# A fifth slot for stacked keys and queries, values packed in 17 columns a head, and shift rows issued by GpSimd

## Chip, cores and metric

One Trainium2 chip, all 8 of its cores, one launch. Each core has the five engines TensorE (PE, its weight loads PEld), VectorE (DVE), ScalarE (ACT), GpSimd (POOL) and SyncE (SP). The metric is the device time of the slowest core in microseconds.

## The reference, cut to what matters

Two transformer layers on x of 2 x 1024 x 512. Layer 0 attends over the head dimension of each token and adds a routed low-rank feed-forward; it is done by 160 us and isn't touched by the change. Layer 1's attention is where the change lies:

```python
xn = _layernorm(x)
q, k, v = proj(wq), proj(wk), proj(wv)          # 32 heads of 16
q, k = _apply_rope(q, sin, cos), _apply_rope(k, sin, cos)
scores = einsum('bnth,bnsh->bnts', q, k) / sqrt(16)
attn = softmax(where(causal, scores, -inf))
out = einsum('bnts,bnsh->bnth', attn, v) @ wo.T
x = x + out + routed_low_rank(xn)
```

## The kernel before, in words

Four cores share a sequence. A core computes keys and values of all 1024 tokens (8 blocks of 128) and the queries of 2 of these blocks, 256 in all. The attention then runs over 8 groups (u) of 4 heads (HG).

For more than bf16's precision each query and key is split into three bf16 parts, which are written to DRAM (`kparts`, `qparts`) and loaded again stacked: 96 rows hold the products of parts that are wanted, so that one matmul gives the scores. A group's stacked queries (`q_stk`, 96 rows of 4 x 256) and keys (`k_stk`, 96 rows of 4 x 1024) lie in one of NSTK = 4 slots, slot u % 4. Slots 1 to 3 share their place with weights of the first layer, slot 0 has a place of its own.

A group has these steps; `attention_plan()` (L114) puts those of all groups into one list, PLAN, and each engine works through its own entries in that order:

- S(u, n), 12 of them: a first pass of the scores, 128 queries by 512 keys (L719). VectorE takes the row maximum of each (L1378, L1380).
- SHIFT(u): VectorE makes the negative maxima (L1384 to L1389), TensorE transposes them (L725), VectorE copies them to `shift_t` (L1396), and SyncE issues two transfers (L385) that put them as rows 96 and 97 into the group's `q_stk`; these rows meet rows of ones in `k_stk` (L471), so that the second pass of the scores has the maximum taken off already.
- X(u, kb), kb = 0 to 7: the second pass, transposed, 128 keys by up to 256 queries for 4 heads (L747), with the causal mask added in six of the eight (L753). ScalarE takes the exponential into `probs` (L1065). For kb = 0 and 4, whose keys are the core's own blocks, GpSimd then sets the upper triangle to zero (the diagonal select, L535).
- PV(u, kb): probabilities by values (L767), in pairs, two to three X behind. It waits for the exponential, and for kb = 0 and 4 for GpSimd's select (semaphore `sel_r`). The weights that it loads are 32 columns of `vpad`: 16 values of the head, a one (its result is the sum of the row), and 15 zeros.
- OUT(u): ScalarE reads the result out (L1070), TensorE turns it, VectorE divides.

The first 24 S pieces (EARLY) are taken ahead of the plan. S pieces of later groups are spread between the X. GpSimd's queue in the attention holds the selects and, in group 2, four subtractions for the low part of wo (L541); ScalarE makes its high part in group 1 (L1080) from `wo_raw`, behind a wait for its transfer.

SyncE issues nearly all transfers, in order. For the attention these are: the first halves of groups 0 to 3, then in the loop over PLAN at each SHIFT a wait for VectorE's copy, the two shift rows, and for u = 0 and 1 the second half of the keys of group u + 2; behind SHIFT 1 the 1024 KB of `wo_raw` (L422); and at each X(u, 7) with u < 4 `load_again(u + 4)` (L374): a wait for that X and six transfers, three of queries (L363) and three of keys (L370). `first_in` counts them, and S(u, 0) waits for it.

`vpad` is set on GpSimd by two memsets with a wait between them (L496, L498), at 6 us; ScalarE copies each block's values into it (L949).

Of the kernel before, what the change touches and what calls it, by code (L numbers as in the profile page):

```python
# [23 lines left out]
P = 128  # L24
# [22 lines left out]
HG = 4  # L47
# [10 lines left out]
OW = 32  # L58
NSTK = 4
HALF = SEQ // 2  # L60
# [53 lines left out]
def attention_plan():  # L114
    ahead = [("S", u, n) for qt in range(NQT) for u in range(NSTK) for n in range(qt * HG, (qt + 1) * HG)][:EARLY]


    queue = [("S", u, n) for u in range(GROUPS) for n in range(len(PIECES)) if ("S", u, n) not in ahead]
    for u in range(GROUPS):
        at = queue.index(("S", u, len(PIECES) - 1)) + 1  # L120
        queue.insert(min(at + (2 if u else 0), len(queue)), ("SHIFT", u))
    start, queue = queue[:START], queue[START:]
    plan, given, rate = ahead + start, 0, len(queue) / ((GROUPS - 1) * T - T // 2)
    project = [("PROJ", i, n) for i in range(NQT) for n in range(1 + 3 * DONE_C)]
    for x in range(GROUPS * T):
        u, kb = divmod(x, T)
        plan.append(("X", u, kb))
        if x > PROJECT_AT[-1]:
            more = min(len(project), -(-len(project) // (GROUPS * T - x)))
            plan, project = plan + project[:more], project[more:]  # L130
        if x % 2 and x >= LAG:
            plan += [("PV", *divmod(x - n, T)) for n in (LAG, LAG - 1)]
        if kb == LAG and u:
            plan.append(("OUT", u - 1))

        while given < min(len(queue), rate * (x + 1)) and x >= (queue[given][1] - NSTK + 1) * T + 2:
            plan.append(queue[given])
# [31 lines left out]
def build(nc, x_d, wq0_d, w0r_d, biases_d, wff_d, lb0_d, wq_d, wk_d, wv_d, wo_d, w1m_d, lb1_d,  # L169
          cos_d, sin_d, mask_d, out_d):  # L170
    ctx = ExitStack()
    with ctx:
        def sb(name, shape, dt=F32):
            return ctx.enter_context(nc.sbuf_tensor(name, shape, dt))
# [9 lines left out]
        xs = sb("xs", [P, T, EMB])  # L184
        vpad = sb("vpad", [P, T, HEADS, OW])
        w1m = sb("w1m", [P, CH, R1 + NEXP])
# [66 lines left out]
        with ExitStack() as later:  # L253
            late_stk = [(later.enter_context(nc.sbuf_tensor(f"q_stk{n}", [P, HG, QS], BF16)),
                         later.enter_context(nc.sbuf_tensor(f"k_stk{n}", [P, HG, SEQ], BF16))) for n in range(1, NSTK)]
            later.enter_context(nc.sbuf_tensor("unused", [P, 2 * CH * (W0 + EMB) - (NSTK - 1) * HG * (QS + SEQ) // 2], F32))
            wo_raw = later.enter_context(nc.sbuf_tensor("wo_raw", [P, CH, EMB], F32))
# [13 lines left out]
        stair_f = sb("stair_f", [P, HALF])  # L271
        q_stk = [q_stk0] + [q for q, _ in late_stk]
        k_stk = [k_stk0] + [k for _, k in late_stk]

# [31 lines left out]
        first_in = [sem(f"first_in{n}") for n in range(NSTK)]  # L306
        tile1_in = [sem(f"tile1_in{n}") for n in range(NSTK)]
        second_in = [sem(f"second_in{n}") for n in range(NSTK)]
        shift_in = [sem(f"shift_in{n}") for n in range(NSTK)]
# [7 lines left out]
        def _(sp):  # L317
# [55 lines left out]

            def load_again(u):  # L374

                sp.wait_ge(S["x_full"], X_AT[("X", u - NSTK, T - 1)] + 1)
                load_queries(u, 0, QS, first_in[u % NSTK])
                load_keys(u, 0, SEQ, first_in[u % NSTK])

            def shift_rows(u):  # L380

                slot = u % NSTK
                sp.wait_ge(S["s_read"], S_AT[("SHIFT", u)] + 1)
                for n in range(2):
                    sp.dma_start(q_stk[slot][KR + n:KR + n + 1, :, :].rearrange("p h s -> p (h s)"),  # L385
                                 shift_t[slot][n * HG * NQT:(n + 1) * HG * NQT, :]).then_inc(shift_in[slot], 16)

# [6 lines left out]
            for n in range(len(JOBS)):  # L394
                write_parts(n)
                if n == JOBS.index((T // 2 - 1, "k")):
                    written(n - 1, n)
                    sp.wait_ge(S["wq_r"], 1)
                    sp.wait_ge(S["wq_done"], CH)
                    for u in range(NSTK):  # L400
                        if u == 1:
                            sp.wait_ge(S["p2_full"], T)
                        load_queries(u, 0, P, first_in[u])
                        load_keys(u, 0, HALF, first_in[u])
# [5 lines left out]
            for u in range(SECOND_EARLY):  # L410
                load_keys(u, HALF, SEQ, second_in[u])
            for u in range(SECOND_EARLY, NSTK):
                load_queries(u, P, QS, tile1_in[u])
            for e in PLAN:
                if e[0] == "SHIFT":
                    shift_rows(e[1])
                    u = SECOND_EARLY + e[1]
                    if u < NSTK:
                        load_keys(u, HALF, SEQ, second_in[u])
                    if e[1] == 1:  # L420
                        sp.wait_ge(S["v_full"], T)
                        sp.dma_start(wo_raw[:, :, :], wo_d.rearrange(rows, p=P)).then_inc(S["wo_in"], 16)  # L422
                elif e[0] == "X" and e[2] == T - 1 and e[1] + NSTK < GROUPS:
                    load_again(e[1] + NSTK)
            for i in range(NQT):
# [6 lines left out]
        def _(pool):  # L432
# [62 lines left out]
            rstd_of(0, 1)  # L495
            g.memset(vpad[:, :, :, HD:], 0.0).then_inc(S["ones_r"], 1)  # L496
            pool.wait_ge(S["ones_r"], 1)
            g.memset(vpad[:, :, :, HD:HD + 1], 1.0).then_inc(S["ones_r"], 1)  # L498
            rstd_of(1, 1)
# [28 lines left out]

            for n, e in enumerate(e for e in PLAN if e[0] == "X"):
                kb = e[2]  # L530
                if kb in OWN:
# [13 lines left out]
        def _(pe):  # L545
# [163 lines left out]
            def score_piece(u, n):  # L709

                h, qt, kh = PIECES[n]
                if n == 0:
                    pe.wait_ge(first_in[u % NSTK], (u // NSTK + 1) * 16 * 2 * NPARTS)
                elif u < NSTK and n == HG:
                    pe.wait_ge(tile1_in[u], 16 * NPARTS)
                elif u < NSTK and n == SECOND:
                    pe.wait_ge(second_in[u], 16 * NPARTS)
# [40 lines left out]
            def weighted(u, kb):  # L758
# [125 lines left out]
        def _(act):  # L884
# [637 lines left out]
```

## Time and profile before

| what | value |
|---|---|
| time, median of 3 runs | 273.47 us (273.01 to 276.62) |
| the profiled execution's own time | 273.82 us |
| its span on the slowest core, core 1 | 272.1 us |
| spans of the 8 cores | 267.5 to 272.1 us |
| busy share: PE, PEld, DVE, ACT, POOL | 85%, 57%, 74%, 47%, 42% |
| DMA | 23.29 MB, all but 0.29 MB through SyncE's queue |

The span runs from the first to the last instruction of a core. The profile shows instructions with their line, the tiles that they write and read, and what ended an engine's idle time before them.

### The profile page before, as it was taken

To read this page: it belongs to the slowest core of one execution; us is meant where nothing else is said; L and a number is where in the kernel's file an instruction comes from. 1 tells how busy PE (TensorE), PEld (TensorE's weight loads), DVE (VectorE), ACT (ScalarE), POOL (GpSimd) and SP (SyncE) were. 2 spreads that over 40 slices of the span, in tenths; PEclk is the share of its full clock that TensorE was granted. 3 is DMA by queue.
4 is the path that set the end of the run, shared out by engine and by line. 5 is a ranking of instruction groups with operands and counts; after the bars stand their busy time and mean duration, and the time that the engine had idled before them with its cause. 6 is when DMAs were issued, how large, how long until landed. Compare 5 with 4: busy or idle time off the path is not lost.

```text
span 272.1 us, 4756 instructions; the slowest of 8 cores (267.5 to 272.1 us)
## 1 busy us (share of the span) xinstructions
PE 232.4 (85%) x1629; PEld 155.0 (57%) x1629; DVE 200.8 (74%) x492; ACT 128.4 (47%) x239; POOL 113.7 (42%) x102
## 2 busy tenths in 40 slices
PE   0567897999999999999886985689597999999974
PEld 0334675787767878788654631145354666667542
DVE  2666689899999989699898497767558588883101
ACT  2477364834557272713353530045565456765320
POOL 4426394794777889986405300001108001101000
PEclk9997797999999999999999995559979799999997
DMA  6996065500212102033374346338506635000002
GB/s 162 310 269 206 0 212 102 154 0 1 60 29 47 40 5 55 0 74 60 86 137 111 65 98 137 51 71 229 117 27 123 113 71 113 0 3 3 0 2 77
DMA packets 32357, 23.29 MB, mean 86 GB/s; under 512 B 23245, under 2 KB 26829, under 8 KB 31950
## 3 DMA queue, kind: packets, MB, share of 16 engines
q1 hardware_dynamic: 32334, 23.00, 35.2%
q8 instruction: 13, 0.21, 0.4%
q14 instruction: 10, 0.08, 0.1%
HBM read 18.50 MB, written 4.46 MB: 84 GB/s over the span
## 4 chain that ended last, share of the span: by engine, by line
PE 55%; DMA 14%; DVE 14%; issue 6%; ACT 5%; SPq 4%; POOL 0%; DVEq 0%; ACTq 0%
PE ps L557 20%; PE ps L767 7%; PE ps L719 6%; DMA k_stk<-kparts 6%; PE ps L747 6%; PE ps L563 3%; DMA raws<-in_wk 3%; DMA raw<-in_w0r 3%; PE ps L569 3%; PE ps L664 2%; DVE ps L1143 2%; PE ps L807 2%; ACT ps L937 1%; SPq L370 1%; DMA kparts<-part 1%
## 5 line engine op out<-in xcount | busy, mean ns | idle before, releaser
L1065 ACT ACTIVATE probs<-ps 128x1024 f32<-128x1024 f32 (+3 forms) x64 | 43.7, 710 | 53.9 <-PE ps L747 34.7
L1378 DVE CUSTOM_DVE_ANT_0 masked<-ps,stair 128x512 bf16<-128x512 f32 x64 | 41.6, 687 | 16.3 <-PE ps L719 16.1
L535 POOL TENSOR_SCALAR_AFFINE_SELECT probs<-probs 128x512 f32<-128x512 f32 x16 | 10.2, 635 | 90.9 <-ACT probs L1065 90.9
L719 PE MATMUL ps<-k_stk,q_stk 96*128 96x512 bf16 x96 | 39.2, 441 | 9.3 <-DMA k_stk<-kparts 7.5
L481 POOL TENSOR_TENSOR prod_qk<-qkv 128x1024 f32<-128x1024 f32 x16 | 38.0, 2386 | 4.3 <-DVE ps L1161 3.2
L492 POOL TENSOR_TENSOR prod_av<-pe,qkv 128x1024 f32<-128x1024 f32 x15 | 35.7, 2398 | 9.2 <-ACT pe L956 9.2
L747 PE MATMUL ps<-q_stk,k_stk 98*128 98x256 bf16 (+5 forms) x256 | 32.8, 245 | 0.8 <-DMA q_stk<-shift_t 0.8
L747 PEld LDWEIGHTS ps<-q_stk,k_stk 98*128 98x128 bf16 x256 | 21.3, 103 | 11.9 <-issue 3.2
L767 PE MATMUL ps<-probs,vpad 128*32 128x256 f32 (+5 forms) x512 | 25.1, 317 | 0.0
L452 POOL TENSOR_TENSOR rstd<-vare,neg_half 128x1 f32<-128x1 f32 x16 | 8.8, 550 | 36.6 <-DVE vare L1107 33.5
L719 PEld LDWEIGHTS ps<-k_stk,q_stk 96*128 96x128 bf16 x96 | 8.9, 102 | 25.7 <-DMA k_stk<-kparts 8.3
L931 ACT CAST part<-ps 128x512 bf16<-128x512 f32 x30 | 17.5, 585 | 11.4 <-PE ps L569 6.0
L1380 DVE TENSOR_REDUCE pmx<-ps 128x1 f32<-128x512 f32 x32 | 20.4, 682 | 3.4 <-PE ps L719 3.4
L563 PE MATMUL ps<-ident,xn 128*128 128x128 f32 x64 | 10.9, 297 | 12.2 <-ACT xn L921 9.7
L1161 DVE TENSOR_REDUCE ps<-prod_qk 128x128 f32<-128x1024 f32 x16 | 19.4, 1211 | 1.9 <-POOL prod_qk L481 1.9
L1143 DVE TENSOR_REDUCE ps<-prod_av 128x64 f32<-128x1024 f32 x16 | 19.1, 1217 | 0.1
L753 PE MATMUL ps<-identb,stair 128*128 128x88 bf16 x96 | 18.3, 211 | 0.0
L921 ACT ACTIVATE xn<-xs,nmr,rstd 128x512 f32<-128x512 f32 x16 | 13.1, 816 | 9.4 <-POOL nmr L454 9.4
L563 PEld LDWEIGHTS ps<-ident,xn 128*128 128x128 f32 x64 | 7.9, 150 | 16.3 <-issue 10.4
L557 PE MATMUL ps<-wff_hi,xn_hi 128*128 128x512 f32 x32 | 14.6, 455 | 2.3 <-DMA lb<-in_lb 1.6
L767 PEld LDWEIGHTS ps<-probs,vpad 128*32 128x32 f32 x512 | 12.6, 112 | 6.6 <-issue 1.4
L557 PE MATMUL ps<-w_lo,xn_hi 128*128 128x452 f32 x32 | 14.9, 465 | 0.0
(169 smaller groups left out, 510.7 us busy)
## 6 DMA issues: line engine op xcount, KB each, us to landing
kparts<-part SPq DMA_DIRECT2D x16, 192.0 KB, 3.4
xs<-in_x SPq DMA_DIRECT2D x8, 256.0 KB, 5.8
k_stk<-kparts SPq DMA_DIRECT2D x8, 192.0 KB, 3.9
k_stk<-kparts SPq DMA_DIRECT2D x12, 128.0 KB, 4.0
k_stk<-kparts SPq DMA_DIRECT2D x4, 384.0 KB, 5.4
raws<-in_wq SPq DMA_DIRECT2D x4, 256.0 KB, 4.9
raws<-in_wff SPq DMA_DIRECT2D x4, 256.0 KB, 8.6
raws<-in_wk SPq DMA_DIRECT2D x1, 1024.0 KB, 9.1
```

What stands on the lines that cost most here:

```text
L481: g.tensor_tensor(prod_qk[:, d:d + h], q[:, d:d + h].unsqueeze(2).broadcast_to([P, h, HD, HKV]), k.unsqueeze(1).broadcast_to([P, h, HD, HK ...
L492: g.tensor_tensor(prod_av[:, d:d + h], pe0[:, d:d + h].unsqueeze(2).broadcast_to([P, h, HKV, HD]), val.unsqueeze(1).broadcast_to([P, h, HK ...
L557: last = te.matmul(bank, xt[a][:, c, :], w[k][:, c, 0:n], start=(i == 0), stop=(stop and i == len(pairs) - 1))
L563: last = te.matmul(bank[:, c * P:(c + 1) * P], src[:, c * P:(c + 1) * P], ident[:, :], start=(c == 0), stop=(c == CH - 1), is_transpose=True)
L719: te.matmul(bank, q_stk[u % NSTK][0:KR, h, qt * P:(qt + 1) * P], k_stk[u % NSTK][0:KR, h, kh * HALF:(kh + 1) * HALF], start=True, stop=Tru ...
L747: last = te.matmul(view[:, b, j * 256 + q0:(j + 1) * 256], k_stk[slot][0:KR + 2, 2 * b + j, kb * P:(kb + 1) * P], q_stk[slot][0:KR + 2, 2 ...
L767: last = te.matmul(po[j * OW:(j + 1) * OW, q0:QS], vpad[:, kb, u * HG + j, :], probs[:, n % P_RING, j, q0:QS], start=(kb == 0), stop=(kb = ...
L1065: sc.activation(probs[:, n % P_RING, :, q0:QS], src, ACT.Exp, scale=SM_SCALE).then_inc(S["x_read"], 1)
L1143: v.tensor_reduce(att_p[:, d:d + h], prod_av[:, d:d + h], AX.X, ALU.add).then_inc(S["att_r"], 1)
L1161: v.tensor_reduce(sc_p[:, d:d + h], prod_qk[:, d:d + h], AX.X, ALU.add).then_inc(S["sc_r"], 1)
L1378: v.tensor_tensor_reduce(masked[:, k % 2, :], src, stair[:, :], 1.0, -3.0e38, ALU.add, ALU.max, col).then_inc(S["s_read"], 1)
L1380: v.tensor_reduce(col, src, AX.X, ALU.max).then_inc(S["s_read"], 1)
```

## The change

NSTK becomes 5, and a new constant FIRST = 4 takes the place of NSTK where the plan, the first halves and the early loads are meant. The fifth slot, q_stk4 and k_stk4, gets 10 KB a partition of its own. `load_again` becomes `load_whole`, with a wait only for groups that reuse a slot; group 4's load is issued behind SHIFT 1, ahead of `wo_raw`. `vpad` holds 17 columns a head, 16 values and a one, and 15 columns of zeros behind the last head, so it takes 17.9 KB a partition in place of 32; PV's weights are still 32 columns and now reach into the heads behind. The two memsets no longer overlap, and the wait between them goes. The shift rows are issued by GpSimd, in the loop over PLAN in which it also does its selects; SyncE keeps its wait at each SHIFT. A fifth memset of ones rows is added.

```diff
 OW = 32
-NSTK = 4
+VW = HD + 1
+NSTK, FIRST = 5, 4
...
-        vpad = sb("vpad", [P, T, HEADS, OW])
+        vpad = sb("vpad", [P, T, HEADS * VW + OW - VW])
...
-        q_stk = [q_stk0] + [q for q, _ in late_stk]
+        q_stk = [q_stk0] + [q for q, _ in late_stk] + [sb("q_stk4", [P, HG, QS], BF16)]
...
-            def load_again(u):
-                sp.wait_ge(S["x_full"], X_AT[("X", u - NSTK, T - 1)] + 1)
+            def load_whole(u):
+                if u >= NSTK:
+                    sp.wait_ge(S["x_full"], X_AT[("X", u - NSTK, T - 1)] + 1)
                 load_queries(u, 0, QS, first_in[u % NSTK])
                 load_keys(u, 0, SEQ, first_in[u % NSTK])
...
             for e in PLAN:
                 if e[0] == "SHIFT":
-                    shift_rows(e[1])
+                    sp.wait_ge(S["s_read"], S_AT[("SHIFT", e[1])] + 1)
                     u = SECOND_EARLY + e[1]
-                    if u < NSTK:
+                    if u < FIRST:
                         load_keys(u, HALF, SEQ, second_in[u])
                     if e[1] == 1:
+                        for u in range(FIRST, NSTK):
+                            load_whole(u)
                         sp.wait_ge(S["v_full"], T)
                         sp.dma_start(wo_raw[:, :, :], wo_d.rearrange(rows, p=P)).then_inc(S["wo_in"], 16)
                 elif e[0] == "X" and e[2] == T - 1 and e[1] + NSTK < GROUPS:
-                    load_again(e[1] + NSTK)
+                    load_whole(e[1] + NSTK)
...
-            g.memset(vpad[:, :, :, HD:], 0.0).then_inc(S["ones_r"], 1)
-            pool.wait_ge(S["ones_r"], 1)
-            g.memset(vpad[:, :, :, HD:HD + 1], 1.0).then_inc(S["ones_r"], 1)
+            g.memset(vpad[:, :, HEADS * VW:], 0.0).then_inc(S["ones_r"], 1)
+            g.memset(vpad[:, :, 0:HEADS * VW].rearrange("p t (h w) -> p t h w", w=VW)[:, :, :, HD:], 1.0).then_inc(S["ones_r"], 1)
...
-            for n, e in enumerate(e for e in PLAN if e[0] == "X"):
-                kb = e[2]
+            def shift_rows(u):
+                slot = u % NSTK
+                pool.wait_ge(S["s_read"], S_AT[("SHIFT", u)] + 1)
+                for n in range(2):
+                    g.dma_start(q_stk[slot][KR + n:KR + n + 1, :, :].rearrange("p h s -> p (h s)"),
+                                shift_t[slot][n * HG * NQT:(n + 1) * HG * NQT, :]).then_inc(shift_in[slot], 16)
+
+            for e in PLAN:
+                if e[0] == "SHIFT":
+                    shift_rows(e[1])
+                if e[0] != "X":
+                    continue
+                n, kb = X_AT[e], e[2]
                 if kb in OWN:
...
-                    last = te.matmul(po[j * OW:(j + 1) * OW, q0:QS], vpad[:, kb, u * HG + j, :], probs[:, n % P_RING, j, q0:QS],
+                    last = te.matmul(po[j * OW:(j + 1) * OW, q0:QS], vpad[:, kb, (u * HG + j) * VW:(u * HG + j) * VW + OW], probs[:, n % P_RING, j, q0:QS],
...
-                sc.copy(vpad[:, t, :, 0:HD], b_v.rearrange("p (h d) -> p h d", d=HD)).then_inc(S["v_r"], 1)
+                sc.copy(vpad[:, t, 0:HEADS * VW].rearrange("p (h w) -> p h w", w=VW)[:, :, 0:HD], b_v.rearrange("p (h d) -> p h d", d=HD)).then_inc(S["v_r"], 1)
```

## Rows read from the trace of the kernel before

**Rows 1.** Spans and mean granted TensorE clock of the cores.

```profile
core 1: 272.1 us, clock 0.925
core 2: 272.0 us, clock 0.925
```

**Rows 2.** Waits of TensorE, core 2, 160 to 272: total us, times, longest.

```profile
PE ps L719 <- DMA k_stk<-kparts: 4.8, 3, 2.1
```

**Rows 3.** The same waits on core 1.

```profile
PE ps L719 <- DMA k_stk<-kparts: 7.5, 3, 2.9
```

**Rows 4.** Timeline of TensorE, core 2: start, us, line, operation [idle before, releaser].

```profile
199.31 0.39 PE L719 MATMUL ps<-k_stk,q_stk 96*128 96x512 bf16 x1 [2.15 <-DMA k_stk<-kparts]
...
212.19 0.39 PE L719 MATMUL ps<-k_stk,q_stk 96*128 96x512 bf16 x1 [0.60 <-DMA k_stk<-kparts]
```

**Rows 5.** Table by stage, core 2: stretch, length, busy us by engine, PEclk, DMA.

```profile
193.18:205.91 12.73, 10.58 (x140) 6.56 (x139) 7.82 (x25) 7.80 (x14) 1.27 (x2) 0.87 0.34 68
205.91:215.49 9.58, 8.95 (x122) 5.42 (x123) 8.26 (x23) 5.60 (x10) 6.21 (x6) 1.00 0.54 118
215.49:250.43 34.94, 34.23 (x491) 22.16 (x485) 26.54 (x83) 22.14 (x37) 5.09 (x8) 1.00 0.25 54
```

**Rows 6.** Timeline of SyncE's queue, core 2, 178 to 194 us.

```profile
178.07 1.46 SPq L385 DMA_DIRECT2D q_stk<-shift_t  x2
...
183.40 1.41 SPq L385 DMA_DIRECT2D q_stk<-shift_t  x2
...
186.77 0.58 SPq L422 DMA_DIRECT2D wo_raw<-in_wo  x1
190.78 1.28 SPq L363 DMA_DIRECT2D q_stk<-qparts  x3
192.10 1.91 SPq L370 DMA_DIRECT2D k_stk<-kparts  x3
```

**Rows 7.** The page's DMA issues, core 1: last number is us to landing.

```profile
wo_raw<-in_wo SPq DMA_DIRECT2D x1, 1024.0 KB, 6.2
```

**Rows 8.** Timeline of ScalarE, core 2: the first of four wo copies.

```profile
197.70 0.61 ACT L1080 CAST wo_hi<-wo_raw 128x512 fp32r<-128x512 f32 x1
```

**Rows 9.** Table by stretch, core 2: last numbers PEclk, DMA share, GB/s.

```profile
184.40:190.00 5.60, 5.60 (x62) 3.25 (x60) 3.28 (x9) 3.25 (x5) 0.64 (x1) 0.80 0.58 142
190.00:197.00 7.00, 6.79 (x97) 4.38 (x95) 5.43 (x17) 4.46 (x7) 0.64 (x1) 1.00 0.83 222
```

**Rows 10.** Chain that ended last, core 2, behind SHIFT 0: start, us, what.

```profile
178.86 2.15 DMA q_stk<-shift_t
```

**Rows 11.** Timeline of GpSimd, core 1, from 6 us.

```profile
6.08 3.51 POOL L496 MEMSET vpad<- 128x4096 f32 x1
9.65 0.55 POOL L498 MEMSET vpad<- 128x256 f32 x1
```

**Rows 12.** Timeline of GpSimd, core 2, from 148 us.

```profile
148.88 5.69 POOL L471 MEMSET k_stk<- 2x2048 f32 x3 [0.29 <-POOL nmr L454]
...
183.37 0.64 POOL L535 TENSOR_SCALAR_AFFINE_SELECT probs<-probs 128x512 f32<-128x512 f32 x1 [28.80 <-ACT probs L1065]
```

**Rows 13.** Timeline of VectorE, core 2: copies of SHIFT 2, 4 and 6.

```profile
192.35 0.20 DVE L1396 COPY shift_t<-ps 16x128 bf16<-16x128 bf16 x1
...
214.74 0.21 DVE L1396 COPY shift_t<-ps 16x128 bf16<-16x128 bf16 x1
...
236.28 0.20 DVE L1396 COPY shift_t<-ps 16x128 bf16<-16x128 bf16 x1
```

**Rows 14.** Timeline of TensorE, core 2: PV pairs from (1,0), (3,0), (5,4), (5,6).

```profile
195.07 1.07 PE L767 MATMUL ps<-probs,vpad 128*32 128x256 f32 x16
...
217.07 1.07 PE L767 MATMUL ps<-probs,vpad 128*32 128x256 f32 x16
...
239.02 0.65 PE L767 MATMUL ps<-probs,vpad 128*32 128x128 f32 x16
...
241.09 0.43 PE L767 MATMUL ps<-probs,vpad 128*32 128x86 f32 x16
```

More of the change, by code:

```diff
@@ L114, in attention_plan @@
 def attention_plan():
-    ahead = [("S", u, n) for qt in range(NQT) for u in range(NSTK) for n in range(qt * HG, (qt + 1) * HG)][:EARLY]
+    ahead = [("S", u, n) for qt in range(NQT) for u in range(FIRST) for n in range(qt * HG, (qt + 1) * HG)][:EARLY]
     queue = [("S", u, n) for u in range(GROUPS) for n in range(len(PIECES)) if ("S", u, n) not in ahead]
@@ L134, in attention_plan @@
             plan.append(("OUT", u - 1))
-        while given < min(len(queue), rate * (x + 1)) and x >= (queue[given][1] - NSTK + 1) * T + 2:
+        while given < min(len(queue), rate * (x + 1)) and x >= (queue[given][1] - FIRST + 1) * T + 2:
             plan.append(queue[given])
@@ L151 @@
 DONE_C = CH - 1
-EARLY, START = NSTK * HG + 2 * HG, 10
+EARLY, START = FIRST * HG + 2 * HG, 10
 PLAN = attention_plan()
@@ L254, in build @@
             late_stk = [(later.enter_context(nc.sbuf_tensor(f"q_stk{n}", [P, HG, QS], BF16)),
-                         later.enter_context(nc.sbuf_tensor(f"k_stk{n}", [P, HG, SEQ], BF16))) for n in range(1, NSTK)]
-            later.enter_context(nc.sbuf_tensor("unused", [P, 2 * CH * (W0 + EMB) - (NSTK - 1) * HG * (QS + SEQ) // 2], F32))
+                         later.enter_context(nc.sbuf_tensor(f"k_stk{n}", [P, HG, SEQ], BF16))) for n in range(1, FIRST)]
+            later.enter_context(nc.sbuf_tensor("unused", [P, 2 * CH * (W0 + EMB) - (FIRST - 1) * HG * (QS + SEQ) // 2], F32))
             wo_raw = later.enter_context(nc.sbuf_tensor("wo_raw", [P, CH, EMB], F32))
@@ L271, in build @@
         stair_f = sb("stair_f", [P, HALF])
-        q_stk = [q_stk0] + [q for q, _ in late_stk]
-        k_stk = [k_stk0] + [k for _, k in late_stk]
+        q_stk = [q_stk0] + [q for q, _ in late_stk] + [sb("q_stk4", [P, HG, QS], BF16)]
+        k_stk = [k_stk0] + [k for _, k in late_stk] + [sb("k_stk4", [P, HG, SEQ], BF16)]
         ps = ctx.enter_context(nc.psum_tensor("ps", [P, 8, 512], F32))
@@ L306, in build @@
         first_in = [sem(f"first_in{n}") for n in range(NSTK)]
-        tile1_in = [sem(f"tile1_in{n}") for n in range(NSTK)]
-        second_in = [sem(f"second_in{n}") for n in range(NSTK)]
+        tile1_in = [sem(f"tile1_in{n}") for n in range(FIRST)]
+        second_in = [sem(f"second_in{n}") for n in range(FIRST)]
         shift_in = [sem(f"shift_in{n}") for n in range(NSTK)]
@@ L372, in load_keys @@
                     at += n * HD
-            def load_again(u):
-                sp.wait_ge(S["x_full"], X_AT[("X", u - NSTK, T - 1)] + 1)
+            def load_whole(u):
+                if u >= NSTK:
+                    sp.wait_ge(S["x_full"], X_AT[("X", u - NSTK, T - 1)] + 1)
                 load_queries(u, 0, QS, first_in[u % NSTK])
                 load_keys(u, 0, SEQ, first_in[u % NSTK])
[L380 to L386, printed above, removed]
             def written(*jobs):
@@ L399, in _ @@
                     sp.wait_ge(S["wq_done"], CH)
-                    for u in range(NSTK):
+                    for u in range(FIRST):
                         if u == 1:
@@ L411, in _ @@
                 load_keys(u, HALF, SEQ, second_in[u])
-            for u in range(SECOND_EARLY, NSTK):
+            for u in range(SECOND_EARLY, FIRST):
                 load_queries(u, P, QS, tile1_in[u])
@@ L713, in score_piece @@
                     pe.wait_ge(first_in[u % NSTK], (u // NSTK + 1) * 16 * 2 * NPARTS)
-                elif u < NSTK and n == HG:
+                elif u < FIRST and n == HG:
                     pe.wait_ge(tile1_in[u], 16 * NPARTS)
-                elif u < NSTK and n == SECOND:
+                elif u < FIRST and n == SECOND:
                     pe.wait_ge(second_in[u], 16 * NPARTS)
```

## The prediction

> **What bounds the kernel now.** I read the spans of the cores first, because the time is that of the slowest: cores 1 and 2 end within 0.1 us of each other [rows 1]. Then I asked, from 160 us on, where the attention runs, what TensorE waits for. On core 2 the largest entry is the arrival of stacked keys, 4.8 us in three waits; on core 1 it is 7.5 us [rows 2, 3]. The first of the three is the second half of group 1's keys, which the change doesn't touch. The other two stand in core 2's PE timeline: 2.15 us before the piece at 199.31 us and 0.60 us before the one at 212.19 us [rows 4]. By the plan these are the first score pieces of groups 4 and 5, the first groups that reuse a slot: their load may start only when the last X of the group four earlier has read the slot.
>
> The table by stage gives the price better than the waits do [rows 5]. Its cuts are the starts of the diagonal selects of X(1,0), X(2,0), X(3,0) and X(7,0), so the last row is four whole groups: 34.94 / 4 = 8.74 us a group, TensorE busy for 34.23 of it at a clock of 1.00, that is at the level of 2.4 GHz. There TensorE bounds the kernel. The group with the first stall takes 12.73 us at a mean clock of 0.87: after the 2.15 us in which TensorE did nothing, part of the group ran at the level of 1.2 GHz. The next group takes 9.58 us. So the two stalls and the slow stretch cost core 2 (12.73 - 8.74) + (9.58 - 8.74) = 4.83 us.
>
> **The fifth slot.** Groups 4 to 7 now go to slots 4, 0, 1 and 2. Group 4 needs no free slot and is issued behind SHIFT 1; groups 5, 6 and 7 are released by X(0,7), X(1,7), X(2,7), a whole group of work earlier than now. The plan, and so the order on TensorE, ScalarE and VectorE, stays as it is, since EARLY and the pacing use FIRST = 4. In the kernel before, group 4's six transfers take SyncE 1.28 + 1.91 = 3.2 us from 190.78 us, and TensorE goes on at 199.31 us [rows 4, 6]. Now they start right behind the keys of group 3, at the place of the transfer of wo, 186.77 us [rows 6], less the 1.4 us of shift rows that leave SyncE: at least 4 us earlier against a wait of 2.15 us, so the wait goes. For group 5 a whole group earlier covers 0.60 us many times over.
>
> What is late next is wo_raw, which now goes out behind group 4. Before, it is issued at 186.77 us, lands 6.2 us later at about 193.0 [rows 6, 7], and ScalarE first reads it at 197.70 us [rows 8]: 4.7 us to spare. Ahead of it come 192 KB of queries and 768 KB of keys (96 rows of 4 x 256 and of 4 x 1024 bf16), 983 thousand bytes; at the 222 GB/s that the DMA engines moved from 190 to 197 us that is 4.4 us, at the 142 GB/s of the stretch before it 6.9 us [rows 9]. With 1.4 us won from the shift rows, 1.7 us remain at the first rate, and 0.8 us are missing at the second. I take nothing, and keep 0.8 for the range. ScalarE's four wo copies of 0.61 us [rows 8] were covered by the stall; in its window ScalarE is busy 7.80 of 12.73 us [rows 5]. That fits into 8.74, but the copies all fall in the second half of the group, 2.44 us beside four exponentials, so I take 0.5 us. First group: 12.73 to 9.24, a gain of 3.49; second: 9.58 to 8.74, a gain of 0.84. Together 4.33 us.
>
> **Shift rows from GpSimd.** Sixteen issues leave SyncE's queue and enter GpSimd's; the bytes are the same. SyncE still waits for each SHIFT. Only the first pair is on the path: SHIFT 0's copy ends, SyncE issues two transfers in 1.46 us from 178.07 us (1.41 us for the second pair), and 2.15 us of DMA lead to X(0,0) [rows 6, 10]. GpSimd's price for an issue is in no row. Its nearest rows are a small memset of 0.55 us [rows 11] and the memset of two partitions of k_stk, 5.69 / 3 = 1.90 us [rows 12]; I take 1.0 us, nearer to the small one because a shift row too is little data. Then the first pair costs 2 x 1.0 - 1.46 = 0.54 us more (from -0.36 to +2.34). Landing I leave at the 2.15 us of [rows 10]. The Trainium skill, page "DMA: Bandwidth & Descriptors", section "Specifications", puts the first byte at about 1 us for a transfer issued by GpSimd and about 0.6 us for one issued by SyncE; no row here shows a GpSimd transfer, and by an estimate from that page the sum would come out 0.4 us higher, 270.7.
>
> In GpSimd's queue the wait for SHIFT and its two issues stand ahead of the next diagonal select, and TensorE's PV waits for that select. The room for the pair is the start of that PV, less the select's 0.64 us [rows 12], less the end of VectorE's shift copy [rows 13, 14]. SHIFT 2: 195.07 - 0.64 - 192.55 = 1.88 us. SHIFT 4: 217.07 - 0.64 - 214.95 = 1.48. SHIFT 6: 239.02 - 0.64 - 236.48 = 1.90. The others have more, and SHIFT 0 finds GpSimd idle for 28.80 us [rows 12]. A pair of 2.0 us overruns them by 0.12 + 0.52 + 0.10 = 0.74 us; at 0.55 us an issue by nothing, at 1.90 us by 1.92 + 2.32 + 1.90 = 6.14 us. The later shift rows are needed a whole group after their SHIFT and are not waited for.
>
> **Values in 17 columns.** The first memset shrinks from 4096 to 120 elements a partition, some 3 of its 3.51 us [rows 11], and a wait between the two goes. GpSimd is idle behind them until VectorE's statistics arrive, so this is worth nothing; if it weren't idle, 3 us. The fifth ones row adds one memset of 1.90 us behind three others at 148.88 us, in front of the idle 28.80 us [rows 12]: nothing. ScalarE's copies write as many elements. PV still loads 32 columns, at starts that are no longer multiples of 32; the surplus columns land in rows of the result that nobody reads. The same count of contiguous columns leads me to zero. The upper bound is a load that takes twice as long: the narrow PV groups run at 0.43 / 16 = 27 ns an instruction [rows 14], and with 54 ns as floor each group would pay 0.43 + 0.21 us (0.65 to 0.86), eight groups 5.1 us.
>
> **Sum.** Core 2: 272.0 - 4.33 + 0.54 + 0.74 = 268.95 us. Core 1 stalls longer and gains more, so core 2 sets the end. The profiled execution took 273.82 us with a span of 272.1, so 1.72 us lie around it, and it stands 0.35 us above the median of 273.47: 268.95 + 1.72 - 0.35 = 270.3 us, 1.2% less than before.
>
> **The rivals.** First, more is gained: GpSimd issues at 0.55 us (-0.36 on the first pair, no select held), ScalarE hides its copies, and the core that ends last has stalled like core 1 rather than like core 2, 2.7 us more by the two totals [rows 2, 3]. The first parts alone give 272.0 - 4.83 - 0.36 + 1.37 = 268.2, and a share of the 2.7 us takes it to about 267. For it speaks that cores 1 and 2 change places easily; against it that one late core is enough.
>
> Second, on the other side: GpSimd's issues hold the selects. The place is the three PVs above. With p us an issue the change is -4.33 + (2p - 1.46) + (6p - 5.26), which is zero at p = 1.38; from there the kernel is slower than before, and at 1.90 us it takes 273.47 + 4.15 = 277.6 us. For it speaks that GpSimd's queue runs in order and that the rooms are below 2 us; against it that GpSimd's smallest rows are at 0.55 us.
>
> Third, PV's weight loads slow down at the odd starts: 270.3 + 5.1 = 275.4 us. Nothing in the trace speaks for it but that no such load is there.
>
> **How the numbers follow.** The forecast has a chance of 0.56, with a range of its own of 268.2 to 272.5 (bounds of the issue near 1 us, and of wo). More gain 0.19, held selects 0.16, slow weight loads 0.07; 0.02 are left for what I don't see. The predicted time is 270.3 us. The range is 266.5 to 276.0: it takes in most of the first rival, the held selects up to p = 1.7 and the third rival. About 2% of 273.47 us, 5.5 us, is what a measurement of this kernel can tell from no change: faster means below 268.0, slower above 278.9. Below 268.0 lie most of the first rival and a little of the forecast, 0.22; above 278.9 only held selects beyond 1.90 us or two rivals together, 0.04; the rest, 0.74, is within.
>
> **What would show it.** In the profile after: no wait of TensorE for k_stk behind the one near 170 us; the windows from X(1,0) to X(3,0) near 9.2 and 8.7 us at a clock of 1.00; wo's first copy on ScalarE without a wait for the DMA; X(0,0) starting some 0.5 us later behind its SHIFT; PV waiting for GpSimd's select for under 1 us in all; narrow PV groups still at 0.43 us. I am wrong if TensorE still waits for group 4, if GpSimd's pair takes much more than 2 us, or if ScalarE waits for wo.

## The result and the profile after

The changed kernel takes 271.63 us in the median of 21 runs (268.84 to 273.19), the kernel before 274.32 us (272.98 to 277.20, 21 runs): a ratio of 0.988, 95% interval 0.985 to 0.990. That is 1.2% less, within 2% and on the side that was forecast; 270.3 us against 273.47 would have been a ratio of 0.988 too. In some executions the cores of one die run longer at a lower clock: the ratios here leave these executions out (the medians include them), and in the profiled execution of the changed kernel cores 4 to 7 were such cores, so its readings are from cores 0 to 3, as far as possible from core 3. The new line numbers are L726 for S, L732 for SHIFT's transposes, L754 for X, L774 for PV, L529 for GpSimd's transfers, L542 for its selects, L548 for its wo subtractions and L1087 for ScalarE's wo copies.

The spans of the cores answer to [rows 1]:

```profile
core 2: 267.3 us, clock 0.948
core 3: 267.5 us, clock 0.932
```

The waits of TensorE on core 3 from 160 us on (total, times, longest) answer to [rows 2, 3]:

```profile
PE ps L732 <- DVE nshift L1396: 2.5, 2, 1.8
PE ps L754 <- DMA q_stk<-shift_t: 2.5, 1, 2.5
PE ps L726 <- DMA k_stk<-kparts: 1.9, 1, 1.9
```

Of the three waits for stacked keys only the first is left. Two other entries have grown: 2.5 us for the shift rows at X(0,0), and a second wait for VectorE's nshift beside the one of 1.8 us. In the kernel before, core 2 had 0.6 us and the 1.8 us alone.

The table by stage, core 3, with cuts at ScalarE's first exponential of X(1,0), X(2,0), X(3,0) and X(7,0), answers to [rows 5]; columns as there:

```profile
191.25:200.79 9.54, 9.01 (x122) 5.71 (x122) 7.84 (x26) 7.61 (x14) 3.29 (x6) 1.00 0.89 222
200.79:210.36 9.57, 8.85 (x122) 5.46 (x121) 8.08 (x23) 5.54 (x9) 6.26 (x7) 1.00 0.60 115
210.36:245.32 34.96, 34.25 (x484) 22.04 (x483) 27.63 (x86) 22.15 (x36) 9.24 (x16) 1.00 0.14 27
```

The group of the first stall is near its forecast (9.54 against 9.24 us) and at a clock of 1.00. The next one takes 9.57 us, as it did before, where 8.74 had been forecast: its stall went and the time didn't.

The chain of waits on core 3 behind SHIFT 0 answers to [rows 10]:

```profile
174.19 0.22 DVE shift_t L1403
...
174.45 0.56 issue
175.02 0.75 POOL q_stk L529
175.76 0.01 issue
175.77 3.44 DMA q_stk<-shift_t
179.21 0.05 issue
179.26 1.03 PE ps L754 x4
```

From the end of the copy (174.41) to X(0,0) (179.26) it is 4.85 us. On core 2 of the kernel before it was 3.01 us, from 178.05 (the end of the copy in its chain) to 181.06. GpSimd starts its first issue 0.61 us behind the copy's end, SyncE started 0.02 us behind it, and the landing, which is that of the second transfer in both chains, takes 3.44 in place of 2.15 us. What SyncE does meanwhile stands in core 3's timeline: it issues the second half of group 2's keys, which in the kernel before stood behind the rows:

```profile
174.43 1.80 SPq L371 DMA_DIRECT2D k_stk<-kparts  x3
...
175.02 1.28 POOL L529 DMA_DIRECT2D q_stk<-shift_t  x2 [20.58 <-DVE shift_t L1403]
```

The timeline of core 3 around two later SHIFTs shows what happens to the selects, and where the second group loses its time:

```profile
192.00 1.03 POOL L529 DMA_DIRECT2D q_stk<-shift_t  x2 [3.26 <-DVE shift_t L1403]
193.03 0.65 POOL L542 TENSOR_SCALAR_AFFINE_SELECT probs<-probs 128x512 f32<-128x512 f32 x1
...
194.23 1.07 PE L774 MATMUL ps<-probs,vpad 128*32 128x256 f32 x16
...
206.57 2.50 POOL L548 TENSOR_TENSOR wo_lo<-wo_raw,wo_hi 128x512 fp32r<-128x512 f32 x2
...
208.10 1.00 DVE L1391 TENSOR_TENSOR pmx<-pmx 128x4 f32<-128x4 f32 x1
...
209.56 0.22 PE L732 MATMUL ps<-identb,nshift 128*16 128x128 bf16 x1 [0.69 <-DVE nshift L1396]
```

X(1,0)'s select stands behind the pair of SHIFT 2, as was feared, but the pair takes 1.03 us, and PV starts at 194.23 without a wait. At SHIFT 4 TensorE waits 0.69 us for VectorE, whose small maximum L1391 takes 1.00 us (0.17 us at SHIFT 0). It isn't new: core 3 of the kernel before, which had no stall for group 5's stack, shows both:

```profile
211.40 1.00 DVE L1384 TENSOR_TENSOR pmx<-pmx 128x4 f32<-128x4 f32 x1
...
212.86 0.22 PE L725 MATMUL ps<-identb,nshift 128*16 128x128 bf16 x1 [0.69 <-DVE nshift L1389]
```

On all eight cores of that kernel this maximum takes 0.98 to 1.00 us.

Some waits stand on some cores only. On core 0 ScalarE meets wo_raw late, and X(6,0) meets its rows late (timeline):

```profile
195.66 0.62 ACT L1087 CAST wo_hi<-wo_raw 128x512 fp32r<-128x512 f32 x1 [0.75 <-DMA wo_raw<-in_wo]
...
234.70 0.61 PE L754 MATMUL ps<-q_stk,k_stk 98*128 98x256 bf16 x4 [0.80 <-DMA q_stk<-shift_t]
```

On core 1 X(6,0) waits 0.50 us, and X(2,0) waits for its rows, 0.22 us on core 1 and 0.80 us on core 2. From the page (its slowest core), the groups of GpSimd's issues and of PV's weight loads:

```profile
L529 POOL DMA_DIRECT2D q_stk<-shift_t x16 | 8.5, 535 | 38.0 <-DVE shift_t L1403 38.0
...
L774 PEld LDWEIGHTS ps<-probs,vpad 128*32 128x32 f32 x512 | 12.4, 110 | 6.4 <-issue 1.4
```

An issue by GpSimd takes 0.54 us on the mean (0.75 us for the first, 0.52 for most others). Where the time went, as means over cores 0 to 3 of both kernels (starts of ScalarE's exponentials in the timelines):

| stretch | before, us | after, us | difference |
|---|---|---|---|
| wait for the shift rows at X(0,0) | 0.75 | 2.26 | +1.51 |
| X(0,0) to X(1,0) | 9.89 | 10.55 | +0.66 |
| X(1,0) to X(2,0) | 13.75 | 9.89 | -3.86 |
| X(2,0) to X(3,0) | 10.46 | 9.56 | -0.90 |
| X(3,0) to X(7,0) | 34.94 | 35.38 | +0.44 |
| X(7,0) to the end | 22.30 | 22.07 | -0.23 |

The sum is -2.38 us; the medians differ by 2.69 us. A single core tells less. On core 2, from which the prediction made its sum, the same stretches together are 0.67 us longer than before (91.11 against 90.44 us); on cores 0, 1 and 3 they are 2.48, 3.92 and 3.84 us shorter. The spans of the four cores fell by 4.6 us on the mean, so 2.2 us of that lie ahead of the rows of SHIFT 0. That is scatter between executions as far as is known: X(0,0)'s exponential starts anywhere from 175.7 to 183.6 us in the profiles of this document.

### The profile page after: what moved, and what is told of

Read it like the earlier page. It is cut to its first block, busy times and chain, and to the rows that moved or that the text cites. A ratio compares the mean times of both kernels' runs of the same rounds, so it can differ in the third digit from the quotient of the medians.

```text
span 270.9 us, 4762 instructions; the slowest of 8 cores (265.4 to 270.9 us)
## 1 busy us (share of the span) xinstructions
PE 230.7 (85%) x1629; PEld 154.7 (57%) x1629; DVE 200.5 (74%) x492; ACT 128.5 (47%) x239; POOL 120.5 (44%) x119
## 3 DMA queue, kind: packets, MB, share of 16 engines
HBM read 18.50 MB, written 4.46 MB: 85 GB/s over the span
## 4 chain that ended last, share of the span: by engine, by line
PE 57%; DVE 19%; DMA 10%; issue 5%; ACT 3%; POOL 3%; SPq 2%; DVEq 0%; POOLq 0%; ACTq 0%
PE ps L564 20%; PE ps L774 8%; PE ps L754 7%; PE ps L726 7%; PE ps L570 4%; DMA raws<-in_wk 4%; DVE ps L1150 3%; DMA raw<-in_w0r 2%; PE ps L576 2%; PE ps L671 2%; DVE ps L1168 2%; PE ps L814 2%; DMA k_stk<-kparts 2%; DVE stat L1109 1%; PE ps L760 1%
## 5 line engine op out<-in xcount | busy, mean ns | idle before, releaser
L1385 DVE CUSTOM_DVE_ANT_0 masked<-ps,stair 128x512 bf16<-128x512 f32 x64 | 41.5, 687 | 12.3 <-PE ps L726 11.9
L726 PE MATMUL ps<-k_stk,q_stk 96*128 96x512 bf16 x96 | 37.5, 423 | 5.8 <-DMA k_stk<-kparts 2.9
L754 PE MATMUL ps<-q_stk,k_stk 98*128 98x256 bf16 (+5 forms) x256 | 31.9, 241 | 2.3 <-DMA q_stk<-shift_t 2.3
L754 PEld LDWEIGHTS ps<-q_stk,k_stk 98*128 98x128 bf16 x256 | 20.6, 100 | 12.9 <-DMA q_stk<-shift_t 3.2
L542 POOL TENSOR_SCALAR_AFFINE_SELECT probs<-probs 128x512 f32<-128x512 f32 x16 | 10.2, 638 | 39.6 <-ACT probs L1072 39.6
L529 POOL DMA_DIRECT2D q_stk<-shift_t x16 | 8.5, 535 | 38.0 <-DVE shift_t L1403 38.0
L774 PE MATMUL ps<-probs,vpad 128*32 128x256 f32 (+5 forms) x512 | 24.4, 311 | 0.0
L726 PEld LDWEIGHTS ps<-k_stk,q_stk 96*128 96x128 bf16 x96 | 8.8, 101 | 21.1 <-issue 6.6
L760 PE MATMUL ps<-identb,stair 128*128 128x88 bf16 x96 | 17.9, 207 | 0.0
L774 PEld LDWEIGHTS ps<-probs,vpad 128*32 128x32 f32 x512 | 12.4, 110 | 6.4 <-issue 1.4
```

The lines of the kernel that those rows point to most:

```text
L726: te.matmul(bank, q_stk[u % NSTK][0:KR, h, qt * P:(qt + 1) * P], k_stk[u % NSTK][0:KR, h, kh * HALF:(kh + 1) * HALF], start=True, stop=Tru ...
L754: last = te.matmul(view[:, b, j * 256 + q0:(j + 1) * 256], k_stk[slot][0:KR + 2, 2 * b + j, kb * P:(kb + 1) * P], q_stk[slot][0:KR + 2, 2 ...
L760: last = te.matmul(view[:, b].rearrange("p (j q) -> p j q", j=2)[:, :, q0:q1], stair[:, k0:k0 + P], identb[:, q0 - at:q1 - at].unsqueeze(1 ...
L1385: v.tensor_tensor_reduce(masked[:, k % 2, :], src, stair[:, :], 1.0, -3.0e38, ALU.add, ALU.max, col).then_inc(S["s_read"], 1)
```

## The experiments

The first four ask for the part of each edit. Each is told with the kernel from which it starts; the numbers of all stand in a table behind the last.

**Shift rows by SyncE, the fifth slot kept.** In SyncE's loop over PLAN the two transfers of before come back, and GpSimd's loop loses its pair:

```diff
 if e[0] == "SHIFT":
     sp.wait_ge(S["s_read"], S_AT[("SHIFT", e[1])] + 1)
+    shift_rows_sp(e[1])
```

> The changed kernel, but with all sixteen shift-row transfers issued by SyncE again (each pair right after the wait for its transposes, ahead of what SyncE loads at that step); the fifth slot and the 17 columns stay. Theory: the issuer costs time, because rows issued by GpSimd reach X(0,0) about 1.8 us later than rows issued by SyncE (4.85 us from the copy's end on core 3 of the changed kernel, 3.01 us on core 2 of the kernel before), and X(2,0) and X(6,0) wait 0.2 to 0.8 us for theirs. So TensorE's wait at X(0,0) falls from 2.0 to 2.5 us back to 0.6 to 0.9 us, X(6,0) waits for nothing, and the kernel comes to about 269.5 us, ratio 0.980 to 0.984 to the kernel before. Rival: GpSimd as issuer is what makes the fifth slot pay, because on SyncE the rows stand behind the 1.9 us of issues of the whole-group loads. Then X(1,0) or X(2,0) waits 2 us or more for its rows, and the time stays at 271.6 or goes up to 273 (0.988 to 0.995). Both expect the waits of groups 4 and 5 for their stacks to stay away.

It takes 275.74 us (12 runs), ratio 1.002, 0.998 to 1.006: the whole gain is gone. X(0,0) waits 0.54 to 0.84 us, as the theory said. But X(2,0) now waits 1.7 to 3.4 us for its rows on all eight cores. Core 0's timeline:

```profile
186.81 0.42 SPq L427 DMA_DIRECT2D wo_raw<-in_wo  x1
187.72 1.24 SPq L364 DMA_DIRECT2D q_stk<-qparts  x3
189.00 1.53 SPq L371 DMA_DIRECT2D k_stk<-kparts  x3
...
200.46 0.61 PE L763 MATMUL ps<-q_stk,k_stk 98*128 98x256 bf16 x4 [2.36 <-DMA q_stk<-shift_t]
```

VectorE had copied the rows by 189.49, SyncE issued them at 190.57 behind the six transfers of group 5, and by the chain of waits the second of them took 9.08 us from 191.33. In or behind this stall TensorE's clock fell to 0.50, the level of 1.2 GHz, on every core; X(1,0) to X(2,0) took 11.5 to 14.4 us and X(2,0) to X(3,0) 11.1 to 12.3: the stall that the fifth slot removes has come back under another name. The rival was right in its mechanism, though 1.002 lies above the 0.988 to 0.995 that it gave, and my theory that the issuer only costs time fell.

**SyncE for groups 0, 1, 5, 6, GpSimd for the rest.** The same edit with `if e[1] in (0, 1, 5, 6)`, and GpSimd's pair with `not in`.

> The changed kernel, with the shift rows of slots 0 and 1 (groups 0, 1, 5, 6) issued by SyncE and those of groups 2, 3, 4 and 7 by GpSimd. Theory (late landing hurts only where the rows are needed soon, at X(0,0), and at X(6,0)): as with SyncE alone, about 269.5 us, ratio 0.980 to 0.985; X(0,0) waits under 1 us, and X(2,0), whose rows GpSimd issues beside the loads of group 5, waits 0 to 0.8 us. Rival (SyncE's queue is the worse place for the rows of SHIFT 2, which stand behind group 5's loads there): this kernel is faster than SyncE alone by 0.5 us or more.

269.56 us (6 runs), ratio 0.985, 0.980 to 0.990. X(0,0) waits 0.55 to 0.76 us, X(2,0) 0.36 and 0.35 us for its rows on two cores and not on the others, X(6,0) nowhere. The rival held: this kernel is 6 us faster than the one with SyncE alone. Late landing hurts where the rows are wanted soon, and in these two runs SyncE's queue is the worse place only for SHIFT 2. From the changed kernel the time doesn't tell this one: the intervals overlap.

**The kernel before with GpSimd as issuer.** L385's two transfers move to GpSimd's loop; four slots and 32 columns stay.

> The kernel before, with one edit: the shift rows are issued by GpSimd. Four slots and 32-column values stay. Theory: the later landing shows by itself: X(0,0) waits 2.0 to 2.5 us in place of 0.6 to 0.9 us, and the kernel is slower by 1.5 to 2.5 us, ratio 1.005 to 1.009; the stalls of groups 4 and 5 for their stacks stay. Rival one (my price of the prediction, 0.54 us for SHIFT 0 alone): ratio 1.000 to 1.003. Rival two: moving the issues frees SyncE and lets groups 4 and 5 be loaded sooner, ratio 0.995 or less.

274.53 us (12 runs), ratio 1.004, 1.000 to 1.007. X(0,0) waits 1.85 to 2.40 us on every core, 1.5 us more than before, as expected. The time shows less than that: on cores 1, 3, 4, 5 and 7 the table by stretches of 2 us shows no fall of the clock behind group 4's stall, which in the kernel before it shows on every core, and on these five X(1,0) to X(2,0) took 10.9 to 11.1 us (before: 12.7 to 16.0). That this comes from the move isn't shown: on cores 0, 2 and 4 of the next kernel, in which SyncE issues as before, the clock doesn't fall there either, and the group took 11.2 to 11.8 us. The ratio lies between the theory (1.005 to 1.009) and the first rival (1.000 to 1.003), and its interval reaches into both, so the price of the move by itself stays open.

**The kernel before with 17 columns.** Only `vpad`'s layout, its memsets, the copy into it and PV's operand.

> The kernel before, with one edit: values in 17 columns a head in place of 32, so that the stationary operand of each PV matmul reads over into the next head's columns and starts at odd places. Theory (the prediction's price): nothing, ratio 0.997 to 1.003, narrow PV groups at 0.43 us and weight loads at 110 to 112 ns. Rival (loads at odd starts are slower, the prediction's upper bound of 5.1 us): ratio up to 1.018, weight loads well over 112 ns.

274.35 us (10 runs), ratio 1.002, 0.998 to 1.005, and in the page the weight loads are as long as in the kernel before (112 ns):

```profile
L767 PEld LDWEIGHTS ps<-probs,vpad 128*32 128x32 f32 x512 | 12.6, 112 | 6.5 <-issue 1.4
```

So the odd starts cost nothing that these runs can tell.

**The wo subtractions later.** To the mixed kernel, in GpSimd's loop:

```diff
-elif e[1] == 2 and kb % 4 in (1, 2):
-    c = kb // 4 * 2 + kb % 4 - 1
+elif e[1] in (2, 3) and kb in (1, 2):
+    c = (e[1] - 2) * 2 + kb - 1
```

> The mixed kernel (SyncE issues the shift rows of groups 0, 1, 5, 6, GpSimd the others) with one edit more: of GpSimd's four subtractions for the low half of wo, the last two run in group 3 (behind X(3,1) and X(3,2)) in place of group 2 (behind X(2,5) and X(2,6)). Theory: the 0.69 us that TensorE waits for VectorE's nshift at SHIFT 4 is GpSimd's doing. VectorE's pmx maximum there takes 0.99 us in place of 0.17 and ends within 0.03 us of GpSimd's second subtraction on core 3 of both the changed and the mixed kernel (209.10 and 209.07; 208.42 and 208.40). With the subtraction moved, pmx takes 0.17 us at SHIFT 4, TensorE waits under 0.1 us there, X(2,0) to X(3,0) falls from 9.57 to about 8.87 us, and the kernel from 269.6 to about 268.9 us, ratio to the kernel before about 0.982. Rival: VectorE is simply full at SHIFT 4 (its maxima of group 5 stand ahead of the shift); then the wait stays at 0.69 us and the time at 269.6.

269.34 us (6 runs), ratio 0.980, 0.975 to 0.985; X(2,0) to X(3,0) is 8.71 to 8.81 us on all cores in place of 9.47 to 9.58, and no wait is left at SHIFT 4. Core 3's timeline:

```profile
205.32 0.17 DVE L1400 TENSOR_TENSOR pmx<-pmx 128x4 f32<-128x4 f32 x1
```

The same instruction that took 0.99 us on this core of the mixed kernel takes 0.17 us on all cores once no GpSimd subtraction runs beside it. So the wait is settled: VectorE was held by GpSimd, not full. The Trainium skill, page "SBUF — State Buffer", section "SBUF: two separate sides", states that VectorE and GpSimd share one pair of ports, which a VectorE operation with two SBUF inputs and a GpSimd operation that reads SBUF hold against each other for a whole instruction; the runs agree, 1.00 against 0.17 us. The whole time doesn't show the gain: the ratios are 0.985 and 0.980, and their intervals overlap. ScalarE waits 0.9 to 2.4 us for wo_raw in this execution, 0.4 to 2.0 us in the mixed one, and X(1,0) to X(2,0) is longer on some cores, so part of the gain may have been lost there.

**SyncE for all rows, ahead of the load.** To the kernel of the first experiment; group 5 is then no longer loaded at X(0, 7):

```diff
 shift_rows_sp(e[1])
+if e[1] == 2:
+    load_whole(NSTK)
```

> SyncE issues all shift rows, as in the first of these runs, but those of SHIFT 2 stand ahead of the load of group 5 in its queue, not behind it (that load starts later by as much as SHIFT 2 comes after X(0,7)). Theory A (the order in SyncE's queue made X(2,0) wait 1.7 to 3.4 us): the rows' issue moves up by the 1.1 us or more that the load's issues took, and by the load's own transfer time of 5 to 6 us, X(2,0) waits under 0.4 us, no drop of TensorE's clock follows, and the kernel comes to 269.5 us as the mixed one did, ratio 0.982 to 0.987. Theory B (the rows wait behind the 1 MB of wo, which is already under way, whoever issues them): X(2,0) still waits 1.5 us or more, and the time stays near 275. Either way GpSimd as issuer is needed only if A is wrong.

269.49 us (6 runs), ratio 0.981, 0.977 to 0.986. No core waits for rows at X(2,0). The order in core 3's timeline:

```profile
188.67 0.20 DVE L1413 COPY shift_t<-ps 16x128 bf16<-16x128 bf16 x1
...
188.90 1.42 SPq L386 DMA_DIRECT2D q_stk<-shift_t  x2
...
190.36 1.47 SPq L364 DMA_DIRECT2D q_stk<-qparts  x3
...
191.87 1.34 SPq L371 DMA_DIRECT2D k_stk<-kparts  x3
```

Theory A holds: 1 MB of wo was under way here too (on core 3 from 186.43 to 196.18 us), so what held the rows in the first experiment is the load ahead of them. The fifth slot needs an order in which the rows go first, not another issuer.

**GpSimd's first pair alone.** To the changed kernel, in SyncE's loop behind the wait for SHIFT 0, so that group 2's keys follow the rows:

```diff
+if e[1] == 0:
+    sp.wait_ge(shift_in[0], 32)
```

> The changed kernel, with SyncE waiting for the landing of SHIFT 0's rows before it issues group 2's second half of keys, so that nothing that SyncE issues stands beside GpSimd's first pair. Theory A (a transfer issued by GpSimd is slow by itself at this place): X(0,0) still waits 1.8 us or more for its rows (2.0 to 2.5 us in the changed kernel, 0.5 to 0.9 us with SyncE as issuer). Theory B (GpSimd's rows lost to the keys that SyncE issues beside them, ahead of which SyncE put them in the kernel before): the wait falls to 1.2 us or less. The later keys may cost time at the second half of group 2; one look, the time itself is not the question.

The one run took 272.13 us, which is too few for a ratio. X(0,0) waits 0.62 to 1.02 us on all cores; the later keys cost TensorE 0.18 and 0.30 us on cores 3 and 5. Core 3's chain of waits:

```profile
177.19 0.56 issue
177.75 0.75 POOL q_stk L531
178.50 0.01 issue
178.51 1.61 DMA q_stk<-shift_t
```

The landing falls from 3.44 to 1.61 us, with the same issuer and the same 0.56 us ahead of it (1.58 to 1.98 us over the eight cores, 2.92 to 3.44 on cores 0 to 3 of the changed kernel). So GpSimd's transfer isn't slow by itself: it lost to the keys that SyncE issued from 0.6 us ahead of it on. This is theory B. From the end of the copy (177.15) to X(0,0) (180.17) it is 3.02 us here, as with SyncE in the kernel before (3.01). The Trainium skill, page "DMA: Bandwidth & Descriptors", section "Issuing engines are not separate DMA queues", states that transfers of all issuers run on the same 16 DMA engines and interleave; what this run shows agrees with it.

**Two versions that follow from this.** To the kernel with rows ahead of the load, all work on wo comes one group later (ScalarE's copies with `e[1] == 2`, GpSimd's subtractions at X(3,5), X(3,6), X(4,5), X(4,6)):

> SyncE issues all shift rows, those of SHIFT 2 ahead of group 5's load (as in the kernel before last), and all work on wo is one group later: ScalarE's four copies behind X(2,4) to X(2,7) in place of X(1,4) to X(1,7), GpSimd's four subtractions behind X(3,5), X(3,6), X(4,5) and X(4,6). Theory: two waits go. TensorE's 0.69 us at SHIFT 4 goes as in the mixed kernel with later subtractions (X(2,0) to X(3,0) 8.7 to 8.9 us in place of 9.5), and ScalarE no longer waits for wo (on some cores X(2,0) waited 0.4 to 1.0 us for ScalarE's probabilities behind such a copy), so X(1,0) to X(2,0) is 9.0 to 9.6 us on every core (the copies' own time lies in group 2 then, where ScalarE has room). That gives about 268.5 us, ratio to the kernel before 0.975 to 0.981. Rival: the copies cost in group 2 what they cost in group 1, or the later subtractions meet another shift; then the time stays at 269.3 to 269.5 us.

268.68 us (6 runs), ratio 0.976, 0.971 to 0.981. X(1,0) to X(2,0) is 9.54 us and X(2,0) to X(3,0) 8.81 us on every core. But four cores now wait for their rows at X(4,0) (0.78, 0.64, 0.28 and 0.23 us), for the reason of X(2,0) once more, as the timeline of core 7 shows:

```profile
205.74 2.50 SPq L364 DMA_DIRECT2D q_stk<-qparts  x3
...
207.62 0.21 DVE L1413 COPY shift_t<-ps 16x128 bf16<-16x128 bf16 x1
...
208.28 1.34 SPq L371 DMA_DIRECT2D k_stk<-kparts  x3
...
209.67 1.31 SPq L386 DMA_DIRECT2D q_stk<-shift_t  x2
...
216.43 0.61 PE L764 MATMUL ps<-q_stk,k_stk 98*128 98x256 bf16 x4 [0.78 <-DMA q_stk<-shift_t]
```

So group 7's load goes behind the rows of SHIFT 4 as well (`if e[1] in (2, 4)`, and at X(u, 7) only group 6 is left):

> The kernel before this one, in which X(4,0) waited 0.64 and 0.78 us on cores 3 and 7 for the rows of SHIFT 4, with the load of group 7 behind the rows of SHIFT 4 in SyncE's queue (as that of group 5 is behind those of SHIFT 2). Theory (the same order decides there too: SyncE issued those rows only at 209.67 us, behind group 7's load, 1.84 us after VectorE's copy of 207.62 to 207.83 on core 7): X(4,0) waits under 0.1 us, X(3,0) to X(4,0) falls from 8.8 to 9.7 us to 8.8 on every core, and the kernel from 268.7 to 268.2 us or a little less, ratio to the kernel before 0.971 to 0.979. Rival: X(4,0) waits for something else beside the rows (ScalarE or GpSimd busy with wo), and the period stays above 9.2 us on the same number of cores.

267.26 us (7 runs), ratio 0.975, 0.971 to 0.979. From X(1,0) to X(7,0) each group now takes the same time on every core within 0.02 us; core 4's table by stage, cut as above:

```profile
190.34:199.88 9.54, 9.00 (x122) 5.63 (x122) 7.84 (x26) 5.71 (x9) 1.27 (x2) 1.00 0.99 238
199.88:208.69 8.81, 8.78 (x122) 5.46 (x121) 7.32 (x23) 7.43 (x13) 1.27 (x2) 1.00 0.59 120
208.69:243.16 34.47, 33.77 (x480) 21.73 (x479) 27.56 (x86) 22.15 (x36) 10.00 (x12) 1.00 0.15 31
```

Its interval lies below that of the changed kernel (0.985 to 0.990), and in it all rows are issued by SyncE. It has the lowest ratio of all here, though its interval overlaps with those of the three kernels at 0.976 to 0.981. In one table, times in us, with the ranges over all eight cores (of the changed kernel, cores 0 to 3):

| kernel | wait for rows at X(0,0) | X(1,0) to X(2,0) | X(2,0) to X(3,0) | ratio |
|---|---|---|---|---|
| before | 0.55-0.91 | 12.7-16.0 | 9.56-12.1 | 1 |
| changed | 1.97-2.49 | 9.54-10.5 | 9.54-9.57 | 0.988 |
| changed, SyncE issues | 0.54-0.84 | 11.5-14.4 | 11.1-12.3 | 1.002 |
| changed, mixed | 0.55-0.76 | 9.64-10.9 | 9.47-9.58 | 0.985 |
| before, GpSimd issues | 1.85-2.40 | 10.9-14.0 | 9.57-9.63 | 1.004 |
| before, 17 columns | 0.55-0.77 | 11.2-13.9 | 9.57-11.7 | 1.002 |
| mixed, subtractions later | 0.54-0.85 | 9.81-11.2 | 8.71-8.81 | 0.980 |
| SyncE issues, rows first | 0.57-0.84 | 9.54-10.9 | 9.47-9.57 | 0.981 |
| changed, keys behind the first pair | 0.62-1.02 | 9.54-9.98 | 9.47-9.58 | one run |
| SyncE issues, rows first, wo work later | 0.54-0.86 | 9.54 | 8.81 | 0.976 |
| the same, rows of SHIFT 4 first too | 0.54-1.00 | 9.53-9.54 | 8.80-8.81 | 0.975 |

## Why the prediction was right, and where its steps were not

The time came out as forecast. The mechanism of the gain was right; that the numbers agree so closely is in part luck, because several steps were wrong and cancelled.

- **The stalls go: right.** No core waits for the keys of group 4 or 5, the clock stays at 1.00 there, and what came of it was the largest term: X(1,0) to X(3,0) fell by 4.76 us on the mean of cores 0 to 3, for 4.33 us in the sum. But the sum's figure was for core 2 alone, and there it fell by 2.23 us; cores 1 and 3, which had stalled longer, gained 6.0 and 7.5. So the 4.33 agrees with the mean by luck.
- **First group 12.73 to 9.24 us: mis-sized by 0.3, and for the wrong part.** It takes 9.54 us at best. The 0.5 us taken for the four wo copies isn't what fills it: in the last two kernels the copies run in group 2, and the first group still takes 9.54 us, the second 8.81. On core 3 of the changed kernel and on core 4 of the last one TensorE is busy for 9.0 us in the first group (8.78 in the second group of the last kernel) and waits twice 0.2 us for VectorE's row maxima; this part wasn't tried apart. On cores 1 and 2 the group takes 9.94 and 10.51 us, with waits of X(2,0) for its rows, 0.22 and 0.80 us, that the sum didn't have.
- **Second group 9.58 to 8.74 us: wrong.** It stayed at 9.54 to 9.57 us on the cores that had 9.56 to 9.58 before. I had asked what is late next behind group 4 (wo), but not behind group 5. It was SHIFT 4: core 3 of the kernel before, which had no stall for group 5's stack, had this 0.69 us wait already. The cause is GpSimd's subtraction beside VectorE's maximum; without it the group takes 8.81 us, next to the forecast.
- **SHIFT 0's pair, +0.54 us: mis-sized, and for the wrong part.** The issue was cheaper than my 1.0 us (the first pair 1.28 us, later ones about 1.03), and the landing, which I left at 2.15 us, became 3.44 us; with 0.6 us ahead of the issue the wait grew by 1.51 us on the mean. The step that failed is "the bytes are the same": they are, but on SyncE the rows stood ahead of group 2's keys, and on GpSimd they ran beside them. The 0.4 us more, my estimate from the first bytes that the Trainium skill gives for the two issuers (page "DMA: Bandwidth & Descriptors", section "Specifications"), can't be checked here, since no row shows a first byte; the landing doesn't show it. With nothing beside it GpSimd's landing was 1.61 us, SyncE's with the keys right behind it 2.15 us, and from the copy's end to X(0,0) both came to 3.0 us.
- **Held selects, +0.74 us: wrong, zero.** At 1.03 us a pair fits into every room; PV waits for no select. The second rival falls with its condition, p over 1.38 us, against 0.52 to 0.75 measured.
- **"The later shift rows are needed a whole group after their SHIFT and are not waited for": wrong.** X(2,0) and X(6,0) wait for theirs on some cores, 0.22 to 0.80 us. More weighty, the step took the move as a price alone. Had the rows stayed on SyncE, X(2,0) would have waited 1.7 to 3.4 us behind group 5's load, and the fifth slot would have brought nothing. The move is what let the slot pay here, at 1.5 us at SHIFT 0, and the better order does it without that price.
- **wo late: within the bound.** I took zero and kept 0.8 us; ScalarE waits 0.75 us on core 0 and not on cores 1 to 3. A wait of ScalarE for wo was one of the signs of being wrong, and it showed on that core.
- **17 columns: right,** zero, by weight loads of 110 and 112 ns and by the run of that edit alone.

Left open is why X(0,0) to X(1,0) grew by 0.66 us. It begins at 1.2 GHz, and on the mean of cores 0 to 3 the granted clock rises 5.85 us behind its start, in place of 4.46 us before; by estimate, 1.4 us more at half the clock cost at most 0.7 us. Why the clock rises later isn't shown; in the last kernel, with the rows early, the stretch is 9.83 to 10.40 us. Open too is why GpSimd's rows for X(6,0) come late on some cores while the DMA engines have little else to do (the second transfer lands in 3.45 and 3.15 us on cores 0 and 1, in 1.54 and 1.57 on cores 2 and 3). Neither was tried apart; where SyncE issues those rows, no core waits for them.

## What to carry to other kernels

A small transfer that someone waits for has to stand ahead of bulk transfers, in its own queue and against other queues alike: moving it to another engine changes its order against both, so ask for each transfer what now runs ahead of it and beside it. When a stall is taken away, look for a core that didn't have it: what that core waits for at the same place is what everybody will wait for. And a wait for one vector engine may be another engine's doing: compare the same instruction's duration at two places before calling the engine full.

## What was unexpected of the hardware

The second of a pair of 2 KB transfers issued by GpSimd landed in 1.61 us with nothing beside it and in 3.44 us beside 384 KB that SyncE issued; issued by SyncE behind a whole-group load, it took 9.08 us. GpSimd needs 0.52 us for such an issue (0.75 us for its first), less than SyncE's 0.62 to 0.74 us, but at SHIFT 0 it began it 0.61 us behind the copy, where SyncE began after 0.02 us. And a VectorE maximum over four elements a partition took 1.00 us in place of 0.17 us, ending 0.03 us after GpSimd's subtraction of 512 elements did.
